# Group attention: a batch's mask rows loaded in two halves, each ahead of its half of the stack

### What is the reference?

```
sim = (qg_n[None, None] * q_n).sum(-1).mean(-1)
sim = (sim - sim.min()) / (sim.max() - sim.min())
pos = sim > 0.9                      # needs min and max over all tokens
logits = jnp.einsum('bqhd,bkhd->bhqk', q * scale, k)
def masked_attn(tok_mask):
    key_mask = jnp.concatenate([jnp.ones((Bx, REG), bool), tok_mask], axis=1)
    l = jnp.where(key_mask[:, None, None, :], logits, -jnp.inf)
    return jnp.einsum('bhqk,bkhd->bqhd', softmax(l), v)
x_pos, x_neg = masked_attn(pos), masked_attn(~pos)
reg_out = (x_pos[:, :REG] + x_neg[:, :REG]) * 0.5
tok_out = jnp.where(pos[:, :, None, None], x_pos[:, REG:], x_neg[:, REG:])
out = jnp.concatenate([reg_out, tok_out], axis=1) @ W_proj + b_proj
```

### What does the change do?

The mask rows of a batch were written by four DMAs, each for all 8 pairs, issued behind the second half of the batch's stack. Now each half of the stack (pairs 0 to 3, pairs 4 to 7) has four mask DMAs of its own, each for 4 pairs, issued in front of that half. There are four semaphores (half, parity of the batch) in place of three, and `max` waits for the masks in front of pair 0 and in front of pair 4. The first two batches' masks are loaded as before after the masks were stored, half by half.

```
-            for b in range(HOSTED if kind == "group" else 0):
-                sp_masks(sp, b)
+                for i in range(2):
+                    sp_masks(sp, b, i)
...
+        def sp_masks(sp, b, i):
+            half = slice(i * PAIRS // 2, (i + 1) * PAIRS // 2)
...
-                    sp.dma_start(st[at, b % KEEP, which], src.unsqueeze(1).to_broadcast([2, PAIRS, S])
-                                 ).then_inc(masked[b % KEEP], 16)
+                    sp.dma_start(st[at, b % KEEP, which, half], src.unsqueeze(1).to_broadcast([2, PAIRS // 2, S])
+                                 ).then_inc(masked[2 * i + b % 2], 16)
...
                 wait(sp, s["scored"], PAIRS * (b - KEEP) + half.stop)
+                if kind == "group" and b >= HOSTED:
+                    sp_masks(sp, b, i)
                 for z in range(2):
                     sp.dma_start(st[64 * z:64 * z + ROW_EXTRA, b % KEEP, :, half].rearrange("p a j s -> p a (j s)"),
                                  K.stack_dram[par][:, :, :, z, half].rearrange("a n d j s -> (n d) a (j s)")
                                  ).then_inc(landed[par][i], 16)
-                if kind == "group" and b >= HOSTED and i == 1:
-                    sp_masks(sp, b)
...
+                if i % (PAIRS // 2) == 0:
                     if kind == "group":
-                        pe.wait_ge(masked[b % KEEP], 64 * (b // KEEP + 1))
-                if i % (PAIRS // 2) == 0:
+                        pe.wait_ge(masked[2 * (i // (PAIRS // 2)) + b % 2], 64 * (b // 2 + 1))
                     pe.wait_ge(landed[b % 2][i // (PAIRS // 2)], LANDED * (b // 2 + 1))
```

More of the change, by code:

```diff
@@ L497, in narrow_attention @@
             "xn", "full0", "full1", "drained0", "drained1",
-            "rotated", "summed", "part", "parted0", "parted1", "landed00", "landed01", "landed10", "landed11", "masked0", "masked1", "masked2", "pool_own", "dve_own",
+            "rotated", "summed", "part", "parted0", "parted1", "landed00", "landed01", "landed10", "landed11", "masked00", "masked01", "masked10", "masked11", "pool_own", "dve_own",
             "maxima", "maxed", "joined", "split", "shifted0", "shifted1", "spread0", "spread1",
@@ L505, in narrow_attention @@
         shifted, spread = [s["shifted0"], s["shifted1"]], [s["spread0"], s["spread1"]]
-        masked = [s["masked0"], s["masked1"], s["masked2"]]
+        masked = [s["masked00"], s["masked01"], s["masked10"], s["masked11"]]
         w = sb("w", [P, 4 if kind == "rope" else 2, C])
@@ L589, in sp_setup @@
             for b in range(HOSTED if kind == "group" else 0):
-                sp_masks(sp, b)
-        def sp_masks(sp, b):
+                for i in range(2):
+                    sp_masks(sp, b, i)
+        def sp_masks(sp, b, i):
+            half = slice(i * PAIRS // 2, (i + 1) * PAIRS // 2)
             if b == 0:
@@ L776, in pe_piece @@
                 pe.wait_ge(landed[b % 2][0], LANDED * (b // 2 + 1))
-                pe.wait_ge(masked[b % KEEP], 64 * (b // KEEP + 1))
+                pe.wait_ge(masked[b % 2], 64 * (b // 2 + 1))
                 pe.matmul(bank[0:RH, 0:S], qblk[:, b % 2, :], qk[:, b % 2, 1, :], start=True, stop=False)
```

### Where does the old version spend its time?

The page is one execution under the profiler, slowest core; times in us unless marked ns, Lnnn a source line. Parts: engine busy times, 40 slices in busy tenths (PEclk is TensorE's granted clock), DMA queues, the critical chain, the costliest instruction groups (busy, mean ns, idle before and its releaser), DMA issues. The chain is left out here.

```text
span 2303.5 us, 52488 instructions
## 1 busy us (share of the span) xinstructions
PE 2030.9 (88%) x20687; PEld 1356.6 (59%) x20687; DVE 1557.1 (68%) x2782; ACT 1174.0 (51%) x1972; POOL 825.8 (36%) x1276
## 2 busy tenths in 40 slices
PE   5999999999959997999589979997599985479996
PEld 3666666666638995665378966664345542335553
DVE  4777878787774444677554447775689965769983
ACT  3444444444323323666533326665478865447874
POOL 4444444444424341332144414440233322423330
PEclk9999999999979997999899989998699997769998
DMA  5000000000000011444000214440334420124441
GB/s 170 1 1 1 1 1 1 1 1 1 2 3 4 5 56 48 124 115 116 2 4 1 56 29 118 121 121 18 86 100 115 109 59 0 43 80 111 117 115 41
DMA packets 157126, 121.01 MB, mean 53 GB/s; under 512 B 13856, under 2 KB 129456, under 8 KB 156884
## 3 DMA queue, kind: packets, MB, share of 16 engines
q1 hardware_dynamic: 156884, 117.65, 18.9%
HBM read 63.48 MB, written 54.12 MB: 51 GB/s over the span
## 5 line engine op out<-in xcount | busy, mean ns | idle before, releaser
L911 DVE TENSOR_REDUCE l_group_mx<-maxima 128x4 f32<-128x1024 f32 x248 | 304.0, 1226 | 60.1 <-PE maxima L704 58.6
L839 ACT ACTIVATE l_group_pr<-scores 128x1024 f32<-128x1024 f32 x256 | 261.5, 1021 | 72.3 <-PE scores L725 69.9
L2195 POOL TENSOR_TENSOR l_wide_tiles_sum<-l_wide_pr 128x256 f32<-128x256 f32 x256 | 180.7, 727 | 212.4 <-ACT l_wide_pr L2138 212.4
L2166 DVE RECIPROCAL l_wide_rc<-bank 128x256 f32<-128x256 f32 x128 | 223.9, 1749 | 8.4 <-PE bank L2099 7.9
L2138 ACT ACTIVATE l_wide_pr<-scores 128x512 f32<-128x512 f32 x256 | 139.1, 595 | 163.1 <-PE scores L2082 163.1
L2150 DVE TENSOR_REDUCE l_wide_mx<-maxima 128x2 f32<-128x512 f32 x248 | 159.4, 685 | 52.7 <-PE maxima L2062 52.3
L2128 ACT ACTIVATE l_wide_qk<-bank 128x512 f32<-128x512 f32 x128 | 76.4, 597 | 174.9 <-PE bank L2049 174.8
L911 DVE TENSOR_REDUCE l_slope_mx<-maxima 128x6 f32<-128x768 f32 x124 | 118.9, 959 | 66.3 <-PE maxima L711 64.7
L911 DVE TENSOR_REDUCE l_rope_mx<-maxima 128x6 f32<-128x768 f32 x124 | 118.8, 958 | 44.0 <-PE maxima L711 42.8
L745 PE MATMUL bank<-l_group_pr,va 128*32 128x256 f32 x2048 | 143.9, 400 | 0.0
L839 ACT ACTIVATE l_slope_pr<-scores 128x768 f32<-128x768 f32 x128 | 103.5, 809 | 78.2 <-PE scores L732 78.0
(11 more groups left out here) (478 smaller groups left out, 4779.6 us busy)
## 6 DMA issues: line engine op xcount, KB each, us to landing
l_group_st<-stack_dram SPq DMA_DIRECT2D x128, 192.0 KB, 3.9
l_slope_st<-stack_dram SPq DMA_DIRECT2D x64, 192.0 KB, 3.7
l_rope_st<-stack_dram SPq DMA_DIRECT2D x64, 192.0 KB, 3.8
stack_dram<-l_group_parts SPq DMA_DIRECT2D x64, 192.0 KB, 2.3
stack_dram<-l_group_parts SPq DMA_DIRECT2D x64, 128.0 KB, 1.9
stack_dram<-l_slope_parts SPq DMA_DIRECT2D x32, 192.0 KB, 2.4
stack_dram<-l_rope_parts SPq DMA_DIRECT2D x32, 192.0 KB, 2.3
stack_dram<-l_slope_parts SPq DMA_DIRECT2D x32, 128.0 KB, 2.2
```

What stands on the lines that cost most here:

```text
L839: act.activation(pr[:, i % AHEAD, :, 0:keys], Tp[:, :, 0:keys], ACT.Exp).then_inc(s["exps"], 1)
L911: dve.tensor_reduce(mx[:, b % 2, :, :, i], max_bank(i, b)[:, :, 0:BLOCKS * keys].rearrange("p z (a k) -> p z a k", k=keys), AX.X, ALU.max, ...
L2166: own.done(dve.reciprocal(rc[:], Ob[i % 2][:, S:2 * S]))
L2195: pool.tensor_tensor(tiles_sum[:, i % 2, z, :], pr[:, i % 2, z, 0:S], pr[:, i % 2, z, S:2 * S], ALU.add).then_inc(s["added"], 1)
```

### How long did it take before?

| what | value |
|---|---|
| measured time, median of 3 | 2300.91 us (2298.48 to 2302.19) |
| the profiled execution | 2305.23 us, its span 2303.5 us |
| TensorE busy over the span | 2030.9 us (88%) |
| VectorE busy | 1557.1 us (68%) |
| stack loads `l_group_st<-stack_dram` | 128 of 192.0 KB, 3.9 us from issue to landing |
| mask loads `l_group_st<-mask_dram` | 128 of 8.0 KB |
| group layers' attention | about 1640 to 1912 us and 2020 to 2283 us |

### What happened to the run time?

New time over old: 0.9975, so close to no change.

| | before | changed |
|---|---|---|
| median of 8 runs each | 2301.11 us (2297.1 to 2302.73) | 2294.39 us (2294.01 to 2295.24) |
| span of the profiled execution | 2303.5 us | 2293.5 us |
| TensorE busy | 2030.9 us | 2028.4 us |
| stack loads, issue to landing | 3.9 us | 3.3 us |

By the medians the changed kernel is 6.7 us faster. The ratio of the runs is 0.9975, with an interval of 0.9965 to 0.9985, which is about 5.8 us of 2301. The number of matmuls and weight loads is the same (20687 each). Most of what went is idle time in front of a batch's first maxima.

What follows compares the result with a forecast made beforehand. TensorE was taken to bound each batch's turn in both group layers, with VectorE close behind. From 2300.9 us, 3.5 us of mask waits were taken off and a little given back to VectorE: 2297.8 us, range 2294.0 to 2301.5.

Steps and rivals of the forecast that it cites:

- TensorE bounds the turn, and only its idle time in front of the first maxima can be won: Both group layers: TensorE busy 19.53 of 20 us, VectorE 18.25; masks matter only where TensorE idles before a batch's first maxima.
- In the turn with the longest wait, the first layer's last, the maxima come 0.9 us sooner: Late turn with 1.68 us idle: maxima need only the first half, so start about 1870.1 instead of 1871.03 us.
- At most 4.5 us of idle in eight or nine later turns, of which 3.5 are won: Later turns, 3.1 and 1.4 us matmul idle by layer: short waits vanish, the long one is halved, about 3.5 us won.
- A little is given back to VectorE: In the sum 2300.9 - 3.5, a little of the gain is lost to VectorE, giving 2297.8 us.
- The start keeps its wait: Layer start: wait stays, as four mask issues still precede it; 5.5 us of the first layer's wait is the start.
- The way to slower: masks in front delay the first half's stack, to about 2306 us: First half's stack lands later than the old landing, 0.6 us in each of eight turns, about 2306 us; slower 0.08.

Runs made afterwards that it cites:

- three batches' masks only: Changed kernel with mask loads only for a layer's first three batches, later ones using masks left in the buffer: 2294.11 us, ratio 0.9979 to the kernel before.

### Why was the prediction right in direction and too small?

**The main cause, shown:** the masks were late because of their place in the queue. Behind the 768 KB of a batch's stack they lost time twice: the issue of the four stack loads came first (1.76 us), and a mask load of 8 KB then took 3.28 to 3.90 us to land, against 1.78 us with no stack load right ahead of it. In eight later turns of the profiled execution TensorE's weight loads waited for them. With the masks, still whole, put in front of the stack, the kernel took 2295.11 us (ratio 0.9982, 0.9973 to 0.9991) and had no such wait after the start; with the masks halved but left behind the stack it took 2298.95 us (0.9999, 0.9991 to 1.0008) and waits stayed; a half of 4 KB took 3.75 us there. The changed kernel has both and took 2294.39 us, 0.9975 of before. TensorE's mean granted clock doesn't carry this gain: over the timed runs it was 0.941 in the kernel before and 0.941 with the whole masks in front.

This is how the Trainium skill describes the queue ("DMA: Bandwidth & Descriptors", section "Queues, rings and completion order"): each DMA engine takes the descriptors of a ring in order, and a load's semaphore increment lands only after every earlier write of that engine. The traces agree: 1.78 us with no stack load right ahead, 3.28 to 3.90 us behind the stack.

Step by step:

- *TensorE bounds the turn, and only its idle time in front of the first maxima can be won.* This held. A turn without waits was as full after (19.53 of 20 us, clock 1.00) as before, and with nearly all mask loads left out the kernel took 2294.11 us, no better than the changed one.
- *In the turn with the longest wait, the first layer's last, the maxima come 0.9 us sooner.* This held: 6.63 us from the first issue to the maxima became 5.76 us, and the idle in front of them went from 1.68 to 0.70 us, now waiting for the stack. The sum behind it was loose: issues that end at 1866.5 us and 3.9 us to landing give 1870.4 us, 0.6 us sooner. Measured, the issues took 1.99 us and the maxima began 3.77 us after them.
- *At most 4.5 us of idle in eight or nine later turns, of which 3.5 are won.* This is the term that was mis-sized. Between the first maxima and the last batch the two traces differ by 2.81 + 2.08 = 4.89 us. The bound was taken from the idle of the matmuls (3.1 and 1.4 us, in seven turns). The weight loads in front of them waited 4.2 and 2.8 us, in eight turns. With the 0.7 us that stayed taken off, the two counts give 3.8 and 6.3 us, and the gain lies between them. The table below shows the same for every profiled layer.
- *A little is given back to VectorE.* Little was: the waits of TensorE's matmuls and weight loads for the row maxima, in both layers, went from 19.2 + 7.2 + 19.7 + 7.6 = 53.7 to 20.1 + 7.5 + 19.3 + 7.5 = 54.4 us.
- *The start keeps its wait.* This step failed. Four mask issues still precede the first maxima, but each load is half as large: 1.36 us instead of 1.78 us to landing in the second layer, and 3.13 and 3.12 us instead of 3.75 and 3.55 us from the first mask load to the first maximum. All four profiled kernels with halves took 3.12 to 3.26 us, both with whole masks 3.55 to 3.75 us. That is 1.05 us in the two layers.
- *The way to slower: masks in front delay the first half's stack, to about 2306 us.* It didn't happen. Stack loads landed 3.3 us after their issue instead of 3.9, with mask issues now between the halves, and the trace has only one wait for a stack, of 0.70 us.

Later waits for masks and the stretch from a layer's first maximum to that of its last batch, in us, by layer:

| kernel | weight loads' waits | matmuls' waits | stretch |
|---|---|---|---|
| before | 4.2 and 2.8 | 3.1 and 1.4 | 226.07 and 224.68 |
| masks halved, behind the stack | 3.1 and 0.6 | 1.6 and 0.4 | 225.46 and 222.66 |
| the same, the last batch's in front | 1.9 and 2.0 | 0.6 and 0.8 | 224.71 and 224.43 |
| changed; whole masks in front; three batches' masks only | 0 | 0 | 222.19 to 223.26, mean 222.67 |

Measured from that mean, the stretch is longer by more than the matmuls waited in five of the six layers with waits, and in none by more than 0.2 us over what the weight loads waited.

So the forecast gain of 3.1 us (2300.9 to 2297.8) was about half of the measured one, which is 6.7 us by the medians and 5.8 us by the ratio. The measured 2294.39 us lies only 0.4 us inside the lower end of the forecast range (2294.0 to 2301.5), and faster by over 0.2 per cent had been given a chance of 0.28, a smaller change 0.64. Start and turns explain 1.05 + 4.89 = 5.9 us in the profiled pair. The stretch behind the last batch's first maxima was 3.66 us shorter there too, but it varies with TensorE's clock (below), and how much of it belongs to the change stays open: with only the last batch's masks in front the kernel took 2297.69 us, with an interval (0.9983 to 1.0001) too wide to tell.

### What carries over to other kernels?

When several loads of one queue must all land before the same instruction, try issuing the small ones first: here 8 KB and 4 KB alike took 3.3 to 3.9 us behind 768 KB. To find such loads, compare one load's time to landing at a quiet place with its time in the loop, and read the waits of the weight loads as well as those of the matmuls when the gain is sized. Splitting a load helped here only where its own length was waited for, at the start of a layer; it did nothing that shows for loads that stood behind others.

### What was not expected of the hardware?

The last stretch of a layer, from the last batch's first maxima to its last exponential, comes in steps: 31.84, 31.84 and 31.85 us, or 33.15 to 33.42 us, in the profiles of the changed kernel and of the four variants, with and without waits for masks in the layer; before it was 34.36 and 34.30 us. The steps go with TensorE's granted clock over the stretch: 0.98 in the shortest three, 0.93 to 0.95 in the middle seven, 0.90 in the two of before. The two layers before, then the two of the changed kernel (busy time by window), with the same 299 matmul records and 16.0 us of VectorE each:

```profile
1871.46:1905.82 34.36, 28.25 (x299) 13.20 (x301) 16.03 (x33) 22.78 (x30) 2.20 (x7) 0.90 0.02 4
...
2249.50:2283.80 34.30, 28.01 (x299) 12.81 (x302) 16.01 (x33) 23.09 (x30) 3.44 (x11) 0.90 0.02 4
...
1867.07:1900.23 33.16, 26.74 (x299) 12.59 (x302) 16.01 (x33) 22.75 (x29) 3.19 (x9) 0.95 0.02 6
...
2241.27:2273.11 31.84, 25.49 (x299) 12.00 (x302) 16.00 (x33) 23.08 (x30) 3.44 (x11) 0.98 0.02 5
```

In the first layer before, in the 10 us behind the 1.68 us of idle, the granted clock was a mix of the two levels, 1.2 and 2.4 GHz:

```profile
1871.00:1881.00 10.00, 9.80 (x97) 4.92 (x101) 7.42 (x11) 5.49 (x8) 1.07 (x3) 0.83 0.02 6
```

In the changed kernel, behind 0.70 us of idle, it stayed at 2.4 GHz at first, and was a mix of the two later in the same stretch:

```profile
1866.00:1876.00 10.00, 8.88 (x105) 4.49 (x107) 8.52 (x16) 6.88 (x11) 2.29 (x7) 1.00 0.15 41
...
1881.00:1891.00 10.00, 7.63 (x77) 3.35 (x78) 1.94 (x8) 6.32 (x8) 1.59 (x5) 0.83 0.02 7
```

The matmuls of the scores show it in the timeline before, the same four instructions at the lower and then at the higher level:

```profile
1873.35 0.61 PE L725 MATMUL scores<-l_group_st 53*128 53x256 bf16 x4
...
1875.45 0.39 PE L725 MATMUL scores<-l_group_st 53*128 53x256 bf16 x4
```

So in these profiles the lower clock goes with 1.3 to 2.5 us more at the end of a layer. That a short wait for masks makes the clock fall is not shown. In the second layer the last batch's first maxima idled as little before as in the changed kernel, both times put down to VectorE:

```profile
2249.07 0.39 PE L704 MATMUL maxima<-l_group_st 50*128 50x256 bf16 x4 [0.29 <-DVE l_group_mx L911]
...
2240.84 0.39 PE L706 MATMUL maxima<-l_group_st 50*128 50x256 bf16 x4 [0.30 <-DVE l_group_mx L913]
```

Yet the stretch behind them had a clock of 0.90 and took 34.30 us before, and 0.98 and 31.84 us in the changed kernel.
